# Experts of the second block summed in PSUM, an earlier first scan, and a new order of work, in a kernel of two adaptive-norm blocks on Trainium2

## The chip, the cores and the metric

The kernel runs on the 8 cores of one Trainium2 chip. Each core takes one of the 8 sequences of the batch and needs nothing from the others; the weights are the same on all. The metric is the device time in microseconds (us) of the slowest core. A core has five engines with queues of their own: TensorE (PE, matrix products into PSUM), VectorE (DVE), ScalarE (ACT), GpSimd (POOL), and SyncE (SP), which here only issues DMAs. In the rows, PEld is TensorE's loading of weights.

## The reference, cut to what matters

The input `x` has 1024 rows of 128 per core. It passes two blocks, and each block has two steps that add to `x`.

```python
h = _layernorm(x) * (1 + ca) + sa
x = x + ga * _L0_attn_ref(h, ...)      # selective scan: 256 channels x 16 states
h = _layernorm(x) * (1 + cb) + sb
x = x + gb * _L0_ffn_ref(h, ...)       # top 2 of 8 experts, and a shared one
h = _layernorm(x) * (1 + ca) + sa      # new modulation
x = x + ga * _L1_attn_ref(h, ...)      # scan: 128 channels x 16 states
h = _layernorm(x) * (1 + cb) + sb
x = x + gb * _L1_ffn_ref(h, ...)       # top 2 of 8 experts
```

The first scan's input is `xc = silu(conv4(h @ W_in) + conv_b)`, and its step width is `dt = softplus((xc @ W_x)[:, :1] @ W_dt + b_dt)`, a product of rank one. Each state goes `h = exp(dt * A) * h + dt * B * xc`. The last expert step is

```python
gates = softmax(x @ gate_w.T + gate_b); top_gates, top_idx = top_k(gates, 2)
expert_out = einsum("bsh,eoh->bseo", x, expert_w) + expert_b
return (take(expert_out, top_idx) * top_gates[..., None]).sum(axis=2)
```

All of it is float32.

## The kernel before

A core works on its 1024 rows in chunks along time: four of 256 for block 0 (`E0`) and 128, 256, 256, 256, 128 for block 1 (`E1`). Channels or states lie on the 128 partitions, time along the free axis, so that one `tensor_tensor_scan` of VectorE runs a recurrence over a chunk.

A chunk of block 0 goes this way. `stats`, `aggr`, `var_eps`, `rstd`, `shift` and `norm` normalize (the power on GpSimd, L825), `xnT` transposes on TensorE, and `hT` scales into `hA` on ScalarE. The convolution is folded into the input weights: `w_conv0` is `w_x_in0` times each of four taps, multiplied on GpSimd (L770) from a copy of the taps that one DMA has spread to all partitions (L623, tile `sums` in the trace, as it lies in the same memory). `xs0` (L1466) multiplies with them, four matmuls and a bias row for each half of the channels. `xdbl0` (L1489) makes `dt_raw`, B and C; ScalarE copies them out; `dtpre0` (L1498, L1500) multiplies the one row `dt_raw` by `w_dt` and adds the bias row. `abs0`, `softexp0`, `softln0` and `dt0` (L975 to L1180) are the softplus. `dtx0` (L839) on GpSimd is `dt * xs`. SyncE copies rows of `dt` and `dtx` to groups of partitions (`dt_rep`, `dtx_rep`, L659), eight copies each. From there run 16 steps `p` of a chunk: ScalarE makes `da` (L998), VectorE `u = dtx * B` (`product`, L1198, B from `spread_b`, L1513) and two scans into ring `h` (L1213), GpSimd multiplies by C into ring `sums` (`hc`, L855), and TensorE sums over states (`sums0`, L1533). Rings: `DP0` = 6 slots of `da`, `HP` = 4 of `h`, `SP0` = 8 of `sums`.

Block 1's scans (L1229) have their product on GpSimd (`u1`, L890). Its last step works so: `logits` (L1568, L1570), `route` on VectorE (ten small operations, L1335 to L1364) give the weight `comb1` of each expert for each row, zero for all but two. `expert1` (L1686) multiplies 128 rows with four experts at once, 128x512 into one bank of PSUM. `mix1` (L1314) on VectorE then adds, expert after expert, output times weight to `x`: 64 operations of 128x128 for the 8 tiles, each waiting for the one before on its tile. The experts' biases are weighted by a matmul with `combT1` (`bias1`, L1678) and added (L1245). `store` writes a chunk when its mixes are done.

What sets the order: each engine has a list of tasks (`PLANNED`: for each kind the places of its tasks in the engine's queue), `BANKS` says which of four PSUM banks each use takes, and `KEEP_WARM` how many idle 128x128 matmuls (L1388) TensorE runs ahead of each use; 153 in all. `WARM` and `WARM_MORE` are such matmuls at the start (L1402, L1406). The gates' rows (`mods_b`, `gate_rows`, L1424 and L1433 on TensorE; L1124 to L1144 on VectorE) are made once, and GpSimd folds them into weights.

## Time and profile before

| what | us |
|---|---|
| median of 3 runs | 319.03 (317.61 to 320.46) |
| own time of the profiled execution | 319.48 |
| its span, slowest core (core 7) | 317.80 |
| spans of the eight cores | 309.5 to 317.8 |
| busy: PE, DVE, ACT, POOL | 260.5, 250.4, 212.7, 171.8 |
| mean granted TensorE clock, core 7 | 0.861 of 2.4 GHz |

The own time is what the run took as a whole; the span reaches from the first to the last instruction in the trace, and all times of day below are counted from its start. A matmul in float32 stands as two records in the trace.

### The profile page before, as it was taken

How to read it: one execution, taken by the hardware profiler on the slowest of the kernel's cores; microseconds unless marked ns; L12 is line 12 of the kernel's file. 1: busy time of each engine (PE TensorE's matmuls, PEld its weight loads, DVE VectorE, ACT ScalarE, POOL GpSimd, SP SyncE). 2: the span in 40 equal slices, each digit the busy share in tenths (PEclk: the TensorE clock that was granted, in tenths of full speed). 3: DMA queues.
4: the chain of work that ended last, by engine and by line, in shares of the span. 5: the costliest groups of instructions: out<-in, count | busy, mean ns of one | idle time of the engine just before them, and what ended most of it. 6: DMA issues, size and time to landing. Idle time of an engine off the chain costs nothing.

```text
span 317.8 us, 5234 instructions; the slowest of 8 cores (309.5 to 317.8 us)
## 1 busy us (share of the span) xinstructions
PE 260.5 (82%) x1548; PEld 184.1 (58%) x1548; DVE 250.4 (79%) x581; ACT 212.7 (67%) x466; POOL 171.8 (54%) x230
## 2 busy tenths in 40 slices
PE   7899899996984897898679987769788954888982
PEld 7766776553762575766656776447565633557530
DVE  1120599829499999989999999988789899995486
ACT  3444689439379699799978987498977977505100
POOL 7533199149374654667666556698426779613000
PEclk9995589567599589999999999969799969597597
DMA  5595832370382038012000700010041172000000
GB/s 101 125 253 151 206 78 73 70 194 4 85 193 56 4 87 224 24 52 49 2 1 5 198 3 0 1 37 32 1 110 34 69 181 54 1 2 17 0 18 25
DMA packets 20094, 22.39 MB, mean 70 GB/s; under 512 B 2361, under 2 KB 18145, under 8 KB 19938
## 3 DMA queue, kind: packets, MB, share of 16 engines
q1 hardware_dynamic: 20066, 22.07, 27.9%
q8 instruction: 12, 0.20, 0.3%
...
HBM read 8.75 MB, written 0.72 MB: 30 GB/s over the span
## 4 chain that ended last, share of the span: by engine, by line
PE 38%; DVE 24%; ACT 14%; issue 9%; DMA 6%; POOL 4%; SPq 3%; DVEq 1%; ACTq 0%; POOLq 0%
DVE h L1213 7%; DVE sums L1229 5%; PE mm L1466 4%; DVE x L1314 4%; PE mm L1533 4%; ACT da L998 4%; ACT L908 3%; PE mm L1614 3%; DMA sums<-in_spread 2%; PE mm L1590 2%; PE b_rep L1513 2%; DVE u L1198 2%; SPq L659 2%; PE mm L1388 2%; PE mm L1498 2%
## 5 line engine op out<-in xcount | busy, mean ns | idle before, releaser
L855 POOL TENSOR_TENSOR sums<-h,c_rep 128x512 f32<-128x512 f32 x64 | 80.8, 1271 | 47.5 <-DVE h L1213 36.8
L1213 DVE TENSOR_TENSOR_SCAN h<-da,carry,u 128x256 f32<-128x256 f32 x96 | 66.8, 733 | 0.5
L998 ACT ACTIVATE da<-dt_rep,pack_mix 128x256 f32<-128x256 f32 x128 | 56.4, 498 | 11.7 <-DVE h L1213 8.6
L1388 PE MATMUL mm<-ident 128*128 128x128 f32 x306 | 43.9, 294 | 2.2 <-ACT h_act L1047 1.1
L1198 DVE TENSOR_TENSOR u<-dtx_rep,b_rep 128x512 f32<-128x512 f32 x64 | 43.6, 687 | 2.1
L1388 PEld LDWEIGHTS mm<-ident 128*128 128x128 f32 x306 | 40.1, 207 | 7.0 <-issue 3.5
L908 ACT ACT_TABLE_LOAD x23 | 29.5, 1283 | 0.4
L890 POOL TENSOR_TENSOR u<-rep 128x256 f32<-128x256 f32 (+1 forms) x24 | 21.8, 931 | 13.2 <-DMA rep<-ddx 6.9
L930 ACT ACTIVATE xn<-x,shift,rstd 128x128 f32<-128x128 f32 x32 | 14.1, 483 | 21.9 <-POOL shift L830 21.8
L1533 PE MATMUL mm<-sums,state_sum 128*32 128x256 f32 x256 | 20.8, 456 | 8.6 <-POOL sums L855 8.6
L1614 PE MATMUL mm<-pack_moe,hw 128*128 128x128 f32 x144 | 21.9, 298 | 5.7 <-DVE hw L1258 4.3
L1614 PEld LDWEIGHTS mm<-pack_moe,hw 128*128 128x128 f32 x144 | 19.4, 206 | 10.4 <-DVE hw L1258 7.4
L1213 DVE TENSOR_TENSOR_SCAN h<-da,u 128x256 f32<-128x256 f32 x32 | 20.1, 671 | 6.6 <-POOL sums L855 6.0
L1590 PE MATMUL mm<-hB,pack_moe 128*128 128x256 f32 x80 | 22.6, 413 | 1.1 <-ACT xs L956 0.6
L890 POOL TENSOR_TENSOR u<-dtx_rep,dt_rep 128x512 f32<-128x512 f32 x16 | 20.2, 1307 | 6.0 <-DVE sums L1229 6.0
L1314 DVE SCALAR_TENSOR_TENSOR x<-mm,comb,x 128x128 f32<-128x128 f32 x64 | 20.0, 346 | 1.9 <-PE mm L1686 0.7
L1229 DVE TENSOR_TENSOR_SCAN sums<-b_rep,carry,u 128x256 f32<-128x256 f32 (+1 forms) x32 | 19.6, 662 | 0.1
L1229 DVE TENSOR_TENSOR_SCAN sums<-u,carry 128x256 f32<-128x256 f32 (+1 forms) x32 | 19.6, 660 | 0.0
L1686 PE MATMUL mm<-pack_blk,hB 128*128 128x512 f32 x32 | 17.6, 667 | 2.2 <-DVE x L1314 1.4
L1546 PE MATMUL mm<-sums,state_sum 128*32 128x256 f32 (+1 forms) x160 | 12.0, 435 | 9.1 <-DVE sums L1229 9.1
L1466 PE MATMUL mm<-hA,w_conv 128*128 128x256 f32 x64 | 18.6, 441 | 0.0
L1533 PEld LDWEIGHTS mm<-sums,state_sum 128*32 128x32 f32 x256 | 7.7, 125 | 18.0 <-POOL sums L855 10.9
(179 smaller groups left out, 505.0 us busy)
## 6 DMA issues: line engine op xcount, KB each, us to landing
...
```

The lines of the kernel that those rows point to most:

```text
L855: pool.tensor_tensor(sums0[:, p % SP0, :, 0:n], h[:, p % HP, :, 0:n], v, ALU.mult).then_inc(s_hc, 1)
L890: pool.tensor_tensor(u1[:, q % UP, :, 0:n], b_rows, dtx_k.unsqueeze(1).to_broadcast([P, 2, n]), ALU.mult).then_inc(s_u1, 1)
L908: act.preload_act_table_set("natural_log_exp_and_others")
L998: ins = act.activation(da0[:, p % DP0, i, 0:n], dt_rep[:, c % 2, n * k:n * k + n], ACT.Exp, scale=a0[:, k, s:s + 1])
L1198: dve.tensor_tensor(u[:, p % UB, :, 0:n], dtx_rep[:, c % 2, n * k:n * k + n].unsqueeze(1).to_broadcast([P, 2, n]), b_rep[:, ip, :, 0:n], A ...
L1213: ins = dve.tensor_tensor_scan(h[:, p % HP, i, 0:n], da0[:, p % DP0, i, 0:n], u[:, p % UB, i, 0:n], carry0[:, ring, i:i + 1] if c else 0.0 ...
L1229: ins = dve.tensor_tensor_scan(sums1[:, q % SP1, i, 0:n], da1(q)[:, i, 0:n], u1[:, q % UP, i, 0:n], carry1[:, ring, i:i + 1] if c else 0.0 ...
L1314: ins = dve.scalar_tensor_tensor(out=x[:, i, :], in0=bank_of("expert1", c, hh, i - v.start)[:, D * e:D * e + D], scalar=comb1[:, i, ee:ee ...
L1388: pe.matmul(mm[:, b, 0:P], ident[:], ident[:], start=True, stop=True)
L1466: pe.matmul(v[:, CW * m:CW * m + n], w_conv0[:, k, P * m:P * m + P], hA[:, o:o + n], start=(k == 0), stop=False)
L1533: ins = pe.matmul(v[R * k:R * k + R, CW * m:CW * m + n], state_sum[:], sums0[:, (KPH * b + k) % SP0, i, 0:n], start=False, stop=(ip == IP ...
L1614: ins = pe.matmul(acc[:, D * i:D * i + D], src[:, P * i:P * i + P], w2[:, e, :], start=(e == 0 and i == 0), stop=(e == NE), skip_group_che ...
```

## The change

The last expert step is turned around. Instead of multiplying each expert's output by its weight on VectorE, the weights are spread to all partitions by TensorE (`cb1`: row e of `combT1`, picked by a column of the identity), VectorE multiplies the inputs `hB` by the weights of two experts at a time (`hw1`), and TensorE sums all experts and the bias in one bank (`second1`), which one addition brings to `x` (`residual_mix1`).

```diff
-            def mix1(c, hh, e):
...
-                for i in range(v.start, v.stop):
-                    ee = 4 * hh + e
-                    ins = dve.scalar_tensor_tensor(
-                        out=x[:, i, :], in0=bank_of("expert1", c, hh, i - v.start)[:, D * e:D * e + D],
-                        scalar=comb1[:, i, ee:ee + 1], in1=x[:, i, :], op0=ALU.mult, op1=ALU.add)
+            def hw1(c, j):
...
+                dve.tensor_tensor(hw[:, j % 2, :, 0:n], by_two(bank_of("cb1", c, j), n),
+                                  hB[:, A1[c]:A1[c] + n].unsqueeze(1).to_broadcast([P, 2, n]), ALU.mult).then_inc(s_hw1, 1)
+
+            def residual_mix1(c):
+                dve.wait_ge(s_sec1, 4 * c + 4)
+                add_to_x(span(3, c), bank_of("acc1", c), s_x3)
...
+            def cb1(c, j):
...
+                for e in (2 * j, 2 * j + 1):
+                    ins = pe.matmul(v[:, CW * (e % 2):CW * (e % 2) + n], ident[0:NE, e:e + 1].to_broadcast([NE, P]),
+                                    combT1[:, 0:n], start=True, stop=True)
...
+            def second1(c, j):
...
+                    for i in tiles:
+                        pe.matmul(acc[:, D * i:D * i + D], combT1[:, P * i:P * i + P], b_e1[:], start=(i == 0), stop=False,
...
+                        ins = pe.matmul(acc[:, D * i:D * i + D], hw[:, j % 2, e % 2, P * i:P * i + P], w_e1[:, e, :],
```

The lead-in: the taps come as one row of 4 KB, which TensorE spreads into PSUM (`conv0_bc`); VectorE multiplies `w_conv0` out of it. The product of `w_x0`'s first column and `w_dt` is made once (`dt_outer`), so `dtpre0` reads `xs` and no longer `xdbl`. `dtx0` is made in halves. The constants `sel_b` are made ahead of the other constants.

```diff
-WARM = 12
-WARM_MORE = 14
+WARM = 6
+WARM_MORE = 2
...
-DP0, DP1 = 6, 4
-HP = 4
-SP0, SP1 = 8, 6
+DP0, DP1 = 8, 4
+HP = 6
+SP0, SP1 = 8, 8
...
-        sums1 = sb("sums1", [P, SP1, 2, CW])
+        sums1 = sums0
...
-                    sp.dma_start(conv0_bc, w["spread"][0:n0].partition_broadcast(P)).then_inc(s_spread, 16)
+                    sp.dma_start(conv0_row, w["spread"][0:n0].unsqueeze(0)).then_inc(s_spread, 16)
...
+                for k in range(UB):
+                    pe.matmul(u[:, k].rearrange("p i t -> p (i t)"), ones_row[:, 0:P], conv0_row[:, BANK * k:BANK * k + BANK],
...
+                for k in range(H0):
+                    ins = pe.matmul(v[:, DI * k:DI * k + DI], row("w_x0_dt")[:, P * k:P * k + P], row("w_dt0"),
...
-                pe.wait_ge(s_xdbl0, c + 1)
...
+                pe.wait_ge(s_xs0, c + 1)
+                for m in range(H0):
+                    for k in range(H0):
+                        ins = pe.matmul(v[:, CW * m:CW * m + n], w_dtf[:, k, P * m:P * m + P], xs[:, c % 2, k, 0:n],
```

All of `PLANNED`, `BANKS` and `KEEP_WARM` are new; `KEEP_WARM` now has 50 matmuls. A line of it:

```diff
-        "dtx0": (13, 25, 36, 56),
+        "dtx0": (13, 14, 23, 24, 47, 48, 66, 67),
```

TensorE's queue at the start, before and then with the change (`u` and `b_rep` written from `ident` are warm-ups, `w_conv` the convolution, `w_dtf` the new product):

```order
L1402 MATMUL u<-ident 128x128 x12
L1412 MATMUL mm<-silu_c,sums 128x1 x2
L1406 MATMUL u<-ident 128x128 x14
L1453 MATMUL mm<-ident,xn 128x128 x2
L1388 MATMUL mm<-ident 128x128 x2
L1478 MATMUL mm<-hA,pack_mix 128x256 x2
L1466 MATMUL mm<-hA,w_conv 128x256 x4
```

```order
L1421 MATMUL b_rep<-ident 128x128 x6
L1446 MATMUL mm<-silu_c,sums 128x1 x2
L1427 MATMUL u<-sums,ones_row 128x512 x2
L1440 MATMUL b_rep<-ident 128x128 x2
L1487 MATMUL mm<-ident,xn 128x128 x2
L1434 MATMUL mm<-rows 128x256 x2
L1500 MATMUL mm<-hA,w_conv 128x256 x4
```

The spreading of the taps and `dt_outer` have come in ahead of the convolution, 18 warm-ups have gone, and `zs0` (L1478) has moved behind it.

VectorE's queue from the end of the softplus to the first scan, before and then with the change:

```order
L1180 SCALAR_TENSOR_TENSOR dt<-mm,dt 128x512
L1124 COPY mods<-mm 128x6
L1126 TENSOR_SCALAR mods<-mods 128x3
L1137 TENSOR_SCALAR sums<-mm 128x512
L1139 SCALAR_TENSOR_TENSOR gates<-sums,mm 128x512
L1142 TENSOR_SCALAR gates<-gates 128x512
L1144 SCALAR_TENSOR_TENSOR gates<-sums,gates 128x512
L1198 TENSOR_TENSOR u<-dtx_rep,b_rep 128x512
```

```order
L1201 SCALAR_TENSOR_TENSOR dt<-mm,dt 128x512
L1221 TENSOR_TENSOR u<-dtx_rep,b_rep 128x512
L1236 SCALAR_TENSOR_TENSOR h<-da,u 128x256 x2
L1221 TENSOR_TENSOR u<-dtx_rep,b_rep 128x512
L1236 SCALAR_TENSOR_TENSOR h<-da,u 128x256 x2
```

The modulation and the gates no longer stand between the softplus and the first product; they come some 13 products later.

VectorE's queue at the end of the program, before and then with the change:

```order
L1364 TENSOR_TENSOR comb<-pick,total 128x8
L1314 SCALAR_TENSOR_TENSOR x<-mm,comb,x 128x128 x2
L1245 TENSOR_TENSOR x<-x,mm 128x256
L1314 SCALAR_TENSOR_TENSOR x<-mm,comb,x 128x128 x2
L1245 TENSOR_TENSOR x<-x,mm 128x128
L1314 SCALAR_TENSOR_TENSOR x<-mm,comb,x 128x128 x36
```

```order
L1383 TENSOR_TENSOR comb<-pick,total 128x8
L1331 TENSOR_TENSOR hw<-mm,hB 128x512 x2
L1270 TENSOR_TENSOR x<-x,mm 128x256
L1331 TENSOR_TENSOR hw<-mm,hB 128x2x128 x4
L1270 TENSOR_TENSOR x<-x,mm 128x128
```

Forty mixes behind the last routing have become six products and two additions.

## Rows read from the trace of the kernel before

**Rows 1.** Windows: us, busy PE, PEld, DVE, ACT, POOL (instructions), clock, DMA share.

```profile
0.00:38.27 38.27, 33.48 (x151) 26.34 (x152) 7.33 (x35) 18.69 (x34) 15.36 (x44) 0.82 0.71 166
38.27:280.02 241.75, 198.83 (x1284) 140.88 (x1284) 217.35 (x445) 187.87 (x411) 152.50 (x174) 0.87 0.25 64
280.02:317.80 37.78, 28.21 (x116) 16.87 (x114) 25.69 (x103) 6.13 (x21) 3.92 (x12) 0.82 0.04 12
```

**Rows 2.** Timeline of 0 to 42 us: start us, us, engine, line, what, count.

```profile
1.93 5.49 PE L1402 MATMUL u<-ident 128*128 128x128 f32 x24 [1.93 <-POOL soft_eps L735]
...
7.64 3.37 PE L1406 MATMUL u<-ident 128*128 128x128 f32 x28
...
24.51 0.60 ACT L975 ACTIVATE dt<-mm 128x512 f32<-128x512 f32 x1 [2.08 <-PE mm L1500]
...
27.75 0.69 DVE L1180 SCALAR_TENSOR_TENSOR dt<-mm,dt 128x512 f32<-128x512 f32 x1 [9.95 <-ACT dt L985]
...
28.47 2.51 SPq L659 DMA_DIRECT2D dt_rep<-dt  x4
...
31.90 1.70 ACT L998 ACTIVATE da<-dt_rep,pack_mix 128x256 f32<-128x256 f32 x4 [2.95 <-DMA dt_rep<-dt]
...
38.27 0.69 DVE L1198 TENSOR_TENSOR u<-dtx_rep,b_rep 128x512 f32<-128x512 f32 x1
```

**Rows 3.** Waits of VectorE between 38 and 281 us: total us, times, longest.

```profile
DVE h L1213 <- POOL sums L855: 6.0, 1, 6.0
```

**Rows 4.** Windows, the columns of rows 1: where the granted clock was low.

```profile
25.00:41.00 16.00, 14.92 (x50) 11.38 (x49) 6.10 (x12) 8.90 (x17) 3.82 (x7) 0.50 0.72 170
...
55.00:69.00 14.00, 14.00 (x56) 7.64 (x54) 7.80 (x13) 5.26 (x12) 2.22 (x3) 0.51 0.51 121
```

**Rows 5.** Timeline of 42 to 75 us, columns of rows 2.

```profile
51.91 0.59 PE L1498 MATMUL mm<-xdbl,rows 1*128 1x256 f32 x2
...
57.24 3.78 PE L1466 MATMUL mm<-hA,w_conv 128*128 128x256 f32 x8
...
60.96 1.22 PE L1468 MATMUL mm<-ones_row,rows 1*128 1x256 f32 x2
```

**Rows 6.** Timeline of 0 to 42 us: the first convolution.

```profile
14.03 2.00 PE L1466 MATMUL mm<-hA,w_conv 128*128 128x256 f32 x8
...
18.51 0.69 PE L1468 MATMUL mm<-ones_row,rows 1*128 1x256 f32 x2
```

**Rows 7.** Groups by line and form: busy us, mean ns | idle before.

```profile
L908 ACT ACT_TABLE_LOAD x23 | 29.5, 1283 | 0.4
...
L1314 DVE SCALAR_TENSOR_TENSOR x<-mm,comb,x 128x128 f32<-128x128 f32 x64 | 20.0, 346 | 1.9 <-PE mm L1686 0.7
...
L930 ACT ACTIVATE xn<-x,shift,rstd 128x128 f32<-128x128 f32 x32 | 14.1, 483 | 21.9 <-POOL shift L830 21.8
...
L1258 DVE TENSOR_TENSOR hw<-h_act,mm 128x512 f32<-128x512 f32 x16 | 10.9, 680 | 2.2 <-PE mm L1600 1.6 <-issue 0.2
```

**Rows 8.** Windows of line L1314 alone, the mixes behind the last scan.

```profile
280.02:317.80 37.78, 17.19 (x56) 0.82 0.04 12
```

**Rows 9.** Timeline of 280 to 318 us, columns of rows 2.

```profile
284.28 0.43 DVE L1167 BATCH_NORM_AGGREGATE mean_var<-stats 128x2 f32<-128x6 f32 x5
...
290.72 0.17 DVE L1335 COPY lgs<-mm 128x16 f32<-128x16 f32 x1 [3.43 <-PE mm L1570]
...
305.10 10.67 DVE L1314 SCALAR_TENSOR_TENSOR x<-mm,comb,x 128x128 f32<-128x128 f32 x32 [0.46 <-PE mm L1686]
```

**Rows 10.** Chain that ended last: start us, us, what.

```profile
115.95 0.93 PE mm L1614 x8
...
183.40 0.87 PE mm L1590 x4
...
303.14 1.93 PE mm L1686 x4
```

**Rows 11.** Windows, the columns of rows 1: the slow part of the tail.

```profile
290.00:301.00 11.00, 10.97 (x38) 8.01 (x37) 5.54 (x30) 2.98 (x14) 0.00 (x0) 0.53 0.00 0
```

More of the change, by code:

```diff
@@ L106, in each @@
                 order[engine].append((name, tuple(int(k) for k in n)))
-    for name in ("first", "x", "conv0", "mix0", "rows", "x_rest", "mods", "low", "blk1", "moe0"):
+    for name in ("first", "conv0", "x", "rows", "mix0", "x_rest", "mods", "low", "blk1", "moe0"):
         order["sp"].append(("load", (name,)))
-    put("pool", "constants", "constants_rest", "w_conv0", "diag_d", "fold_out0", "fold_moe0", "w_conv1", "fold_blk1")
+    put("pool", "constants", "constants_sel", "constants_rest", "diag_d", "fold_out0", "fold_moe0", "w_conv1", "fold_blk1")
     put("act", "silu_c", "neg_a", "low_rank")
-    put("pe", "warm_up", "mods_a", "warm_more", "mods_b", "gate_rows", "low_rank")
-    put("dve", "mods_a", "mods_b", "neg_a", "gates")
+    put("pe", "warm_up", "mods_a", "conv0_bc", "dt_outer", "warm_more", "mods_b", "gate_rows", "low_rank")
+    put("dve", "mods_a", "w_conv0", "dt_outer", "mods_b", "neg_a", "gates")
     for pos in range(4):
@@ L149, in tasks @@
     each("pe", "sums1", NP1 // KPH)
-    each("dve", "mix1", N1, 2, 4)
-    for c in range(N1):
-        for hh in range(2):
-            for i in range(E1[c] // P):
-                order["pe"].append(("expert1", (c, hh, i)))
+    each("pe", "cb1 second1", N1, 4)
+    each("dve", "hw1", N1, 4)
     for f in range(2):
@@ L253 @@
-        "residual0": (75, 144, 223, 306),
-        "shared": (142, 192, 265, 353),
-        "hws": (143, 193, 268, 354),
-        "residual_moe0": (147, 195, 270, 355),
-        "product": (17, 20, 23, 26, 29, 30, 35, 38, 41, 42, 45, 49, 52, 55, 58, 61, 64, 69, 73, 80, 83,
[24 rows of a table removed]
-        "route": (89, 90, 91, 92, 93, 94, 95, 99, 100, 101, 102, 103, 156, 157, 158, 159, 160, 161, 162,
[5 rows of a table removed]
+        "mods_a": (0,),
+        "w_conv0": (4,),
+        "dt_outer": (5,),
+        "mods_b": (122,),
+        "neg_a": (6,),
@@ new lines @@
+        "warm_more": (3,),
+        "mods_b": (29,),
+        "gate_rows": (19,),
+        "low_rank": (15,),
+        "xnT": (4, 12, 14, 36, 37, 53, 98, 132, 77, 96, 122, 159, 136, 176, 188, 199, 207),
+        "xs0": (6, 7, 17, 18, 22, 25, 39, 41),
+        "zs0": (8, 16, 28, 44),
+        "xdbl0": (10, 21, 33, 42),
+        "dtpre0": (9, 20, 31, 45),
+        "out0": (34, 51, 95, 129),
+        "combT0": (52, 69, 103, 137),
+        "spread_b": (11, 13, 23, 26, 38, 49, 73, 90),
+        "sums0": (24, 27, 30, 32, 35, 40, 43, 47, 64, 76, 85, 94, 102, 112, 121, 127),
@@ L321 @@
+        "out1": (131, 164, 175, 193, 195),
+        "combT1": (152, 178, 194, 206, 215),
+        "sums1": (128, 130, 153, 160, 168, 173, 186, 190, 191, 192),
+        "cb1": (154, 155, 158, 169, 179, 180, 182, 184, 196, 197, 200, 203, 208, 209, 213, 214, 218,
+            219, 221, 223),
+        "second1": (156, 157, 163, 170, 181, 183, 185, 187, 198, 202, 204, 205, 211, 212, 216, 217, 220,
+            222, 224, 225),
+        "logits": (46, 56, 99, 133, 138, 177, 189, 201, 210),
     },
@@ L532, in wait @@
                 engine.wait_ge(s, n)
-        nt1 = [n // P for n in E1]
-        exp1_before = [2 * sum(nt1[:c]) for c in range(N1)]
-        mix1_before = [8 * c for c in range(N1)]
         def bank_use(name, args):
             c = args[-1] if args else 0
-            one = {"mods_a": (s_mods, 2), "mods_b": (s_mods, 4), "gate_rows": (s_gates, 2), "low_rank": (s_low, 1)}
+            one = {"mods_a": (s_mods, 2), "mods_b": (s_mods, 4), "gate_rows": (s_gates, 2), "low_rank": (s_low, 1),
+                   "dt_outer": (s_conv0, UB + 1)}
             if name in one:
@@ L568, in bank_use @@
                 return ("acc", args[0]), (s_x1, args[0] + 1)
-            if name == "expert1":
-                c, hh, i = args
-                return (name, c, hh, i), (s_mix1, mix1_before[c] + 4 * hh + 4)
+            if name == "cb1":
+                c, j = args
+                return (name, c, j), (s_hw1, 4 * c + j + 1)
+            if name == "second1" and args[1] == 0:
+                return ("acc1", args[0]), (s_x3, args[0] + 1)
             return None
@@ L1371, in route @@
                 ins.then_inc(s_route[f], 1)
-            run(dve, "dve", {"mods_a": mods_a, "mods_b": mods_b, "neg_a": neg_a, "gates": gates_, "stats": stats_,
+            run(dve, "dve", {"mods_a": mods_a, "w_conv0": w_conv0_, "dt_outer": dt_outer, "mods_b": mods_b, "neg_a": neg_a, "gates": gates_, "stats": stats_,
                              "aggr": aggr, "var_eps": var_eps_, "dt0": dt0, "dt1": dt1, "product": product,
@@ L1692, in _ @@
                            "second0": second0, "xz1": xz1_, "dtpre1": dtpre1, "xdbl1": xdbl1_, "cmat": cmat,
-                           "out1": out1, "combT1": combT1_, "bias1": bias1, "expert1": expert1})
+                           "out1": out1, "combT1": combT1_, "cb1": cb1, "second1": second1})
 def kernel(**inputs):
```

318 lines of the change are left out of this document (166 added, 152 removed), and 137 rows, old and new, of tables (KEEP_WARM, PLANNED).

## The prediction

> **What bounds the kernel now.** I read the busy time in three stretches first [rows 1]. The borders are two events on VectorE: its first product for a scan, at 38.27 us [rows 2], and the end of its last scan, at 280.02 us, where the third stretch begins. The reader is to see that VectorE works 217.35 of the 241.75 us between them, 90%. It is the bound there. Before 38.27 it works only 7.3 us and after 280.02 only 25.7 of 37.8: both ends are chains through all engines. So I predict three lengths and add them: lead-in, scans, tail. The profiled execution's own time is 319.48 us, a span of 317.80 and 1.68 around it; the median of the runs is 319.03, so a sum made on the profile needs no correction. In the middle stretch only 24.4 us of VectorE are idle, and the waits [rows 3] name the largest: 6.0 us for a free slot in the ring `h`, which GpSimd (L855) hands back late because it waits for the sums of TensorE. The rest are shorter waits and gaps between instructions.
>
> The second thing to read is TensorE's granted clock [rows 4]. It stood at 0.50 (1.2 GHz) from about 25 to 41 us, and again from 55 to 69 us, although TensorE was busy in that whole stretch. Before that fall it ran matmuls of one row (L1498 [rows 5], L1500). The matmuls themselves show the price: ten of the convolution and bias of one chunk take 5.2 us at 2.4 GHz (14.03 to 19.2) [rows 6] and half of them 4.9 us at 1.2 GHz (57.24 to 62.1) [rows 5], so 9.8 for all.
>
> **The change part by part: lead-in.** Before, the weights of the convolution wait for a 512 KB broadcast and for four multiplies on GpSimd, so the convolution starts at 14.03 [rows 6]. Now one row of 4 KB is loaded, TensorE spreads it, VectorE multiplies. Step by step: 6 warm-up matmuls instead of 12, which took 5.49 us [rows 2], end at 1.93 + 2.75 = 4.7. `mods_a` ends at 5.4. The spread is two matmuls of 512 columns, as many columns as the four of 57.24 [rows 5], 3.8 us at 1.2 GHz, half of it at 2.4: they end at 7.3 to 9.2. The multiplies, 0.68 each (the size of L1258 [rows 7]), give the weights 0.7 later. Beside it runs the normalization: GpSimd's constants no longer stand ahead of it, and its steps give a transposed, scaled `hA` at about 9.8 to 10.9. Now `dt_outer` stands in front: two one-row matmuls of 256 columns, 0.69 us [rows 6] to 1.22 us [rows 5] each, so the convolution starts at 10.5 to 12.7.
>
> From there: convolution 5.2 to 9.8 us. I take 7.5, half of it at the lower clock, and 12.2 as its start: 19.7. `xs` (0.6): 20.3. ScalarE then does six normalizations (0.48 each) and a table load (1.28) [rows 7], to 24.5; beside them TensorE does `zs0`, the biases and the four new matmuls with `w_dtf`, to 23.8. From the convolution's end to Abs that is 4.8 us; over `xdbl` and its one-row matmuls it was 5.3 (19.2 to 24.51 [rows 2]). Little is gained there. Abs, Exp, Ln and `dt0` took 24.51 to 28.44 [rows 2]; less the table load between them 2.65 us, so `dt` is ready at 27.1. Before, 9.8 us passed from there to the first product, because `mods_b` and the gates stood ahead of it on VectorE until 38.3 [rows 2]. Now they stand behind, `dtx` is made in halves and its first two copies go out behind the first two of `dt`. The first two landed when da began, 31.90, 3.45 us after `dt`; two issues of 0.63 later [rows 2] is 4.7, so the first product stands at 31.8. With 2.4 GHz all the way it would be 27.8 (convolution from 10.5 to 15.7, `dt` at 23.1). With 1.2 GHz all the way 38.4: convolution to 22.5, TensorE's own queue of 8.4 us to 31.0, `dt` at 33.7 and 4.7 more. All starts taken at the early end give the first, at the late end the second.
>
> The trace shows that the first 24 warm-up records took 5.49 us and the 28 after them 3.37, 0.229 against 0.120 us each [rows 2]: the array began slow and was fast once they had run. The Trainium skill (TensorE: Matmul & The Clock Gate, Part 1: The HAM clock gate) says that the throttled state is the default and activity releases it. That speaks against this change, which cuts 26 warm-ups to 8 and fills their place with one-row matmuls: by that rule alone the lead-in is nearer to 38.4 than to 27.8, and the sum would be some 5 us higher than mine; by the row alone, activity of any kind would do, and it would be lower.
>
> **Scans.** What moves on VectorE: gates and `mods_b` come in (2.8 us), four `hw1` of 128x256 (0.42) and four of 128x512 (0.68 [rows 7]) come in, 4.4; statistics of two tiles come in, 0.9; eight mixes of 0.347 go out (2.8), and of chunk 3 three operations of 0.41, 1.2. Net +4.1. Of the idle time the 6.0 us wait is the one that the change touches. Scan 15 needs ring slots, and so the first group of sums. It will be asked for at 31.8 + 14 x 1.96 (one product, two scans) + 3.3 (`dt0`, gates) - 1.3 = 61. TensorE reaches it from 28.5 through work that I count at 20 us at 2.4 GHz and 40 at 1.2 GHz: at 48.5 or 68.4. That is a wait of 0 to 7.4; midway there is none, I take 2.0. So 241.75 + 4.1 - 4.0 = 241.9. ScalarE gets two more table loads of 1.28; it works 188 of 242 us there and hides them. Keep-warm matmuls fall from 153 to 50 in the whole program; that gives TensorE time and takes activity away. The matmuls that the mix adds here, some 5 us net for chunks 0 and 1, lie beside VectorE's work; if they stood ahead of the sums in the queue they would lengthen its wait by as much, which the upper end of the wait (7.4) holds.
>
> **Tail.** Before, 56 of the 64 mixes lie behind the last scan, 17.2 us on VectorE [rows 8], one chain on `x`: from 305.10 to 315.8 it does nothing else [rows 9]. They become 12 products, 7.1 us, and the bound passes to TensorE. In order, counted from the last scan: `y1` and the routing of chunk 2 (its logits are ready now), the residual of chunk 3 and its statistics, done at 5.2. From the end of the statistics to the logits took 6.0 us before (284.71 to 290.72 [rows 9], two chunks in each other's way), I take 5.0; routing with one product between its steps 3.4, transposition and copy 1.0: `combT1` of chunk 3 at 14.6. Behind that TensorE has four `cb1` of 0.87, four `second1` of 0.93 [rows 10], 0.4 of bias, half of all that for chunk 4 and 0.8 of its logits and transposition: 12.0 us. Waits on VectorE between them: at the end cb1, product, second1 alternate, 2.4. The last sum and the store cost 2.3, as before. 14.6 + 12.0 + 2.4 + 2.3 = 31.3; I take 31.0. At 1.2 GHz, which the tail before saw for 11 of its 38 us (0.53 [rows 11]), the 12.0 doubles and hides the waits: 41.
>
> Sum: 31.8 + 241.9 + 31.0 = 304.7, and 1.7 around it: **306.4 us**, 4% less than before.
>
> **The rivals.** *All goes well*: 2.4 GHz in the lead-in (27.8), the 6.0 us wait gone and 4 us of the small ones with the deeper rings (8 `da0`, 6 `h`): 235.9, tail 29: 292.7 + 1.7 = 294.4. For it: the rings are larger. Against: the clock row above. *The tail gives nothing*: TensorE takes what VectorE saves, tail 37.8: 313.2 (at 41, 316.4). For it: each expert costs two passes on TensorE instead of one (0.87 and 0.93 for two experts of a chunk, against 0.97 for the same columns once [rows 10]), and before, this clock fell in the tail. Against: VectorE's 10.7 us at the end go. *The lead-in gives nothing*: 1.2 GHz all through, 38.4, and the wait of 7.4: 247.3; with 31.0 and 1.7 318.4, no change. *Slower*: TensorE stays at 1.2 GHz in lead-in and tail, because half the warm-ups and two thirds of the keep-warm matmuls are gone: 38.4 + 247.3 + 41 + 1.7 = 328.4. It decides from the point where the convolution, the `w_dtf` matmuls and chunk 3's mix all run at 0.50. Against it: before, the clock came back at 41 and at 69 us, within or right behind stretches of 128-row matmuls [rows 4]. The change may also miss its word in part: VectorE's share of the mix falls from 20.0 us [rows 7] to 11.5, not to nothing, and if `hw1` ran slower than L1258 the tail would show it.
>
> **How the numbers follow.** Chances: forecast 0.54, all goes well 0.22, tail gives nothing 0.10, lead-in gives nothing 0.09, slower 0.05. About 1% is what a measurement of this kernel can tell from no change, 315.8 to 322.2. Faster: the first three but the upper end of the third, 0.86; within: the fourth and that end, 0.09; slower 0.05. The range leaves out the slower case, half of the fourth, and a small part of the best: 294 to 317.
>
> **What would show it.** In the profile after: first product of a scan on VectorE at 31.8 (27.8 to 38.4); convolution start at 12.2; mean duration of the first warm-ups 0.23 us per record and the convolution's duration between 5.2 and 9.8; last scan at 273.7; from there 31 us, with VectorE idle in it and TensorE busy; longest wait of a scan on GpSimd 2 us. Wrong: a first product after 36, a stretch of scans over 250, which would mean that waits unknown to the old order have come, or a tail over 36.

## The result, and the profile after

The changed kernel took 346.01 us (median of 4 runs, 344.54 to 347.11), the kernel before 319.55 beside it. The ratio is 1.082, with a 95% interval of 1.076 to 1.087: 8% slower, where I had forecast 4% faster (306.4) and a range up to 317.

The slowest core is core 5, its span 342.80 us, the execution's own time 344.54. The borders are those of [rows 1]: the first product, and the end of the last scan, now at 292.37. The windows of the changed kernel, with the columns of [rows 1]:

```profile
0.00:30.29 30.29, 24.00 (x78) 15.86 (x79) 6.63 (x33) 16.87 (x28) 12.86 (x41) 0.81 0.64 154
30.29:292.37 262.08, 213.78 (x1241) 150.21 (x1240) 223.52 (x451) 195.08 (x425) 154.77 (x181) 0.81 0.25 64
292.37:342.80 50.43, 47.80 (x188) 39.22 (x188) 16.68 (x59) 4.92 (x18) 2.56 (x8) 0.53 0.03 10
```

The lead-in shrank from 38.3 to 30.3. The scans grew from 241.8 to 262.1, and the tail from 37.8 to 50.4. In the tail VectorE works 16.7 us, 9 less than before, as intended. But TensorE is busy for 47.8 of 50.4 us, at a granted clock of 0.53: it is the bound, at half speed. Three windows of the same view show how long such stretches are now:

```profile
268.00:285.00 17.00, 17.00 (x65) 12.00 (x65) 10.50 (x17) 6.77 (x18) 8.44 (x11) 0.50 0.05 13
292.00:316.00 24.00, 23.42 (x95) 18.88 (x96) 10.00 (x39) 3.56 (x13) 2.56 (x8) 0.51 0.02 5
319.00:342.00 23.00, 21.49 (x81) 18.18 (x81) 5.65 (x19) 0.65 (x3) 0.00 (x0) 0.50 0.03 9
```

The engine had hardly a gap in them, and ran at 1.2 GHz all the same. Read in windows of 1 us, the clock is low for about 157 us of the span, against about 86 before. The chain that ended last, in order of time, names what TensorE was busy with:

```profile
297.29 3.71 PE mm L1717 x8
300.99 0.85 PE mm L1728 x4
301.85 2.00 PE mm L1733 x8
...
304.28 2.00 PE mm L1717 x4
...
308.38 2.00 PE mm L1733 x8
310.38 2.00 PE mm L1717 x4
312.38 3.56 PE mm L1733 x16
...
316.19 0.37 ACT combT L1102
...
320.32 3.71 PE mm L1733 x16
324.03 3.71 PE mm L1717 x8
...
340.53 0.29 DVE x L1270
```

L1717 is the gate broadcast `cb1`, L1733 `second1`, L1728 its bias; down to 315.94 they are those of chunk 2. I had priced them at 0.87 for four records and 0.93 for eight, at 2.4 GHz [rows 10]. Here they take 2.00 each. The line of ScalarE is the copy that makes `combT1` of chunk 3 ready, the point that I had set at 14.6 us after the last scan; it ends at 24.2. The groups by line and form say the same of all of them (busy us, mean ns | idle before):

```profile
L1733 PE MATMUL mm<-pack_blk,hw 128*128 128x128 f32 x128 | 30.1, 412 | 0.7 <-DVE hw L1331 0.7
...
L1717 PE MATMUL mm<-combT,ident 8*128 8x256 f32 x48 | 20.8, 594 | 0.3 <-ACT combT L1102 0.2
...
L1717 PE MATMUL mm<-combT,ident 8*128 8x128 f32 x32 | 7.1, 368 | 0.0
```

The form is what to look at: `8*128` is a matmul that contracts over 8 partitions, that is, over 8 rows of its operands. VectorE's waits between 30 and 293 us (answering to [rows 3]):

```profile
DVE hw L1331 <- PE mm L1717: 7.6, 6, 3.6
DVE lgs L1354 <- PE mm L1606: 5.0, 2, 4.8
DVE u L1221 <- DMA dtx_rep<-dtx: 5.0, 1, 5.0
DVE h L1236 <- ACT da L1006: 4.0, 2, 2.3
```

No wait for GpSimd's `sums`, of 6.0 us before, is among them. Instead VectorE waits for the broadcasts, with the last scans queued behind it, for the logits, and for ScalarE. (The third line is the wait ahead of the first product.) In the lead-in, the timeline over which the forecast went step by step (columns of [rows 2]):

```profile
11.39 3.78 PE L1500 MATMUL mm<-hA,w_conv 128*128 128x256 f32 x8
...
15.10 0.76 PE L1502 MATMUL mm<-ones_row,rows 1*128 1x256 f32 x2
...
15.79 2.00 PE L1500 MATMUL mm<-hA,w_conv 128*128 128x256 f32 x8
...
24.62 0.69 DVE L1201 SCALAR_TENSOR_TENSOR dt<-mm,dt 128x512 f32<-128x512 f32 x1 [9.56 <-ACT dt L993]
...
30.29 0.70 DVE L1221 TENSOR_TENSOR u<-dtx_rep,b_rep 128x512 f32<-128x512 f32 x1 [4.97 <-DMA dtx_rep<-dtx]
```

One core can mislead (the kernel before has cores from 309.5 to 317.8), so the experiments are compared by means over the eight cores of the profiled execution, and by the median time (that of before was 318.8 to 320.0 beside them). Layer 0 (the scans of block 0) reaches from the first product to the start of the last one, layer 1 (those of block 1) from there to the start of the last scan, the tail from there to the end. A ratio below is that to the kernel before, measured beside it, and what follows in parentheses is its 95% interval.

| kernel | time, us | first product | layer 0 | layer 1 | tail |
|---|---|---|---|---|---|
| before | 319.6 | 36.5 | 163.9 | 73.7 | 39.2 |
| changed | 346.0 | 31.6 | 172.9 | 84.9 | 49.9 |
| `a_rows128z` | 319.1 | 32.2 | 173.1 | 78.6 | 31.6 |
| `a_direct` | 319.9 | 32.3 | 172.8 | 79.2 | 31.5 |
| `a_rows32z` | 340.9 | 32.2 | 173.5 | 81.0 | 46.0 |
| `a_keep4` | 353.2 | 31.8 | 173.3 | 93.1 | 50.8 |
| `a_keepb` | 364.0 | 33.4 | 181.2 | 93.2 | 48.8 |
| `b_nokeep` | 329.8 | 39.2 | 166.3 | 78.3 | 39.9 |
| `b_mix8` | 349.3 | 36.7 | 162.5 | 78.3 | 64.8 |
| `b_mixd` | 325.3 | 36.5 | 162.2 | 74.6 | 45.0 |
| `b_mixe` | 321.8 | 36.7 | 162.0 | 84.6 | 31.9 |
| `b_mixf` | 326.2 | 36.3 | 162.8 | 85.4 | 36.6 |
| `z_warm` | 319.0 | 32.4 | 171.9 | 79.3 | 31.2 |
| `z_gates` | 322.4 | 36.4 | 171.4 | 78.3 | 31.2 |
| `z_warm_gates` | 324.8 | 37.0 | 172.3 | 78.8 | 31.5 |
| `z_wgr` | 328.6 | 37.1 | 173.1 | 78.5 | 31.7 |
| `z_act` | 319.3 | 32.4 | 173.2 | 78.0 | 31.6 |
| `z_keepb` | 337.4 | 32.6 | 178.5 | 86.0 | 33.2 |
| `z_row` | 324.8 | 31.8 | 178.5 | 78.1 | 31.3 |

### The profile page after: what moved, and what is told of

Read it like the earlier page. It is cut to its first block and busy times, and to the rows that moved or that the text cites. A ratio compares the mean times of both kernels' runs of the same rounds, so it can differ in the third digit from the quotient of the medians.

```text
span 342.8 us, 5150 instructions; the slowest of 8 cores (330.9 to 342.8 us)
## 1 busy us (share of the span) xinstructions
PE 285.6 (83%) x1506; PEld 205.3 (60%) x1506; DVE 246.8 (72%) x540; ACT 216.9 (63%) x470; POOL 170.2 (50%) x230
## 5 line engine op out<-in xcount | busy, mean ns | idle before, releaser
L862 POOL TENSOR_TENSOR sums<-h,c_rep 128x512 f32<-128x512 f32 x64 | 81.0, 1280 | 55.9 <-DVE h L1236 32.3
L1331 DVE TENSOR_TENSOR hw<-mm,hB 128x512 f32<-128x512 f32 (+1 forms) x20 | 11.7, 585 | 30.4 <-PE mm L1717 28.7
L1733 PE MATMUL mm<-pack_blk,hw 128*128 128x128 f32 x128 | 30.1, 412 | 0.7 <-DVE hw L1331 0.7
L1733 PEld LDWEIGHTS mm<-pack_blk,hw 128*128 128x128 f32 x128 | 26.5, 308 | 5.1 <-issue 3.9
L1717 PE MATMUL mm<-combT,ident 8*128 8x256 f32 (+1 forms) x80 | 27.9, 503 | 0.3 <-ACT combT L1102 0.2
L1628 PE MATMUL mm<-hB,pack_moe 128*128 128x256 f32 x80 | 24.9, 448 | 2.0 <-ACT h_act L1055 1.9
L1500 PE MATMUL mm<-hA,w_conv 128*128 128x256 f32 x64 | 22.4, 511 | 0.0
L1571 PE MATMUL mm<-sums,state_sum 128*32 128x256 f32 x256 | 18.2, 404 | 5.0 <-POOL sums L862 5.0
L1717 PEld LDWEIGHTS mm<-combT,ident 8*128 8x128 f32 x80 | 18.6, 273 | 6.2 <-issue 3.0
L1628 PEld LDWEIGHTS mm<-hB,pack_moe 128*128 128x128 f32 x80 | 16.6, 226 | 6.2 <-ACT h_act L1055 3.2
L1500 PEld LDWEIGHTS mm<-hA,w_conv 128*128 128x128 f32 x64 | 15.9, 258 | 6.5 <-issue 3.6
```

The lines of the kernel that those rows point to most:

```text
L862: pool.tensor_tensor(sums0[:, p % SP0, :, 0:n], h[:, p % HP, :, 0:n], v, ALU.mult).then_inc(s_hc, 1)
L1500: pe.matmul(v[:, CW * m:CW * m + n], w_conv0[:, k, P * m:P * m + P], hA[:, o:o + n], start=(k == 0), stop=False)
L1628: ins = pe.matmul(v[:, CW * k:CW * k + n], w1[:, 2 * j + k, :], hB[:, A0[c]:A0[c] + n], start=True, stop=True)
L1717: ins = pe.matmul(v[:, CW * (e % 2):CW * (e % 2) + n], ident[0:NE, e:e + 1].to_broadcast([NE, P]), combT1[:, 0:n], start=True, stop=True)
L1733: ins = pe.matmul(acc[:, D * i:D * i + D], hw[:, j % 2, e % 2, P * i:P * i + P], w_e1[:, e, :], start=False, stop=(e == NE - 1), skip_grou ...
```

## Experiments: what slowed TensorE

Three theories were set against each other. Theory A: the broadcasts over 8 rows let the clock stay low. Theory B: the loss of keep-warm matmuls, 153 to 50, does. Theory C: it is the doubled work of TensorE and the new order, and the clock is a bystander.

**Broadcast from the token-major weights** (`a_direct`).

```diff
-                pe.wait_ge(s_combT1, c + 1)
+                pe.wait_ge(s_route[1], NR1 * (c + 1))
...
-                    ins = pe.matmul(v[:, CW * (e % 2):CW * (e % 2) + n], ident[0:NE, e:e + 1].to_broadcast([NE, P]),
-                                    combT1[:, 0:n], start=True, stop=True)
+                    for i in range(n // P):
+                        o = CW * (e % 2) + P * i
+                        ins = pe.matmul(v[:, o:o + P], comb1[:, A1[c] // P + i, e:e + 1].to_broadcast([P, P]), ident[:],
+                                        start=True, stop=True)
```

> The changed kernel with the gate broadcast made straight from the token-major weights: a column of them repeated 128 times is the stationary operand, the identity streams through; 128 live rows, twice as many matmuls of half the columns, and no wait for the transposition and its copy. Theory A: as with 128 rows of replicated weights, time 313-326, the tail at 2.4 GHz for most of it. Theory B: 342-352, clock 0.50 in the tail as before. Theory C: 342-352; where the wait for the transposition was what counted, 335-342.

Measured: 319.91 us, ratio to before 1.001 (0.997 to 1.004). That is 26 us less than the changed kernel, all of it in layer 1 and the tail. A is supported, but not yet shown: with the 8 rows went also the wait for the transposed weights `combT1`, and each broadcast became two of half the columns.

**No keep-warm in the kernel before** (`b_nokeep`).

```diff
-KEEP_WARM = (0, 0, 2, 0, 4, 1, ...
+KEEP_WARM = (0,) * 158
```

> The kernel before with its 153 keep-warm matmuls taken out (warm-ups of the lead-in kept), nothing else. Theory B: time at granted 0.50 rises from 86 us towards the 157 of the changed kernel, time 335-350. Theory A: these matmuls hold up single stretches only; 320-328, low time under 120 us. Theory C: 317-321, as they do no work.

329.81, ratio 1.034 (1.029 to 1.040), the clock low for about 166 us. The keep-warm matmuls are worth 10 us there, but with more low time than the changed kernel it is 16 us faster than that: the length of the low time alone does not set the time. Its tail hardly changed.

**Four more keep-warm matmuls ahead of each pair of broadcasts** (`a_keep4`).

```diff
                 keep_warm(bank[name])
+                if name[0] == "cb1":
+                    for _ in range(4):
+                        pe.matmul(mm[:, bank[name], 0:P], ident[:], ident[:], start=True, stop=True)
```

> The changed kernel with four more keep-warm matmuls (128 rows, 128 columns) ahead of each of the 20 pairs of gate broadcasts, whose 8 rows stay. Theory B: the clock of the tail returns to 2.4 GHz; the 80 added matmuls (0.11 to 0.14 us a record there, two records each) cost 17 us of TensorE in all and the time falls to 325-338. Theory A in its strict form (8-row matmuls hold the clock low by themselves): the clock stays at 0.50, and the added 0.275 us records lengthen the tail by 7 to 20: 352-368. If A and B both hold in part, the clock rises for parts and the time is 338-352.

353.23, ratio 1.107 (1.101 to 1.114). The clock did rise, to 0.79 over the last 52 us of the slowest core, after 0.53:

```profile
299.00:351.00 52.00, 49.39 (x284) 42.06 (x284) 17.32 (x60) 5.02 (x18) 2.57 (x8) 0.79 0.03 10
```

So, against the strict form of A, matmuls over 8 rows do not hold the clock low whatever stands between them. But the added matmuls (96 records, 15.0 us in these 52) take what the clock gives, and more: the tail is 50.8. As a cure, B fails.

**Only the rows** (`a_rows128z`).

```diff
-        combT1 = sb("combT1", [NE, CW])
+        combT1 = sb("combT1", [128, CW])
...
+                pool.memset(combT1[:], 0.0).then_inc(s_const, 1)
...
+                if c == 0:
+                    act.wait_ge(s_const, N_CONST)
...
-                act.copy(combT1[:, 0:E1[c]], bank_of("combT1", c)[0:NE, 0:E1[c]]).then_inc(s_combT1, 1)
+                act.copy(combT1[0:NE, 0:E1[c]], bank_of("combT1", c)[0:NE, 0:E1[c]]).then_inc(s_combT1, 1)
...
-                    ins = pe.matmul(v[:, CW * (e % 2):CW * (e % 2) + n], ident[0:NE, e:e + 1].to_broadcast([NE, P]),
+                    ins = pe.matmul(v[:, CW * (e % 2):CW * (e % 2) + n], ident[0:128, e:e + 1].to_broadcast([128, P]),
```

> The changed kernel with the gate broadcast contracting over 128 rows: the mixing weights lie in the first 8, zeros in the other 120, and the selecting operand is 128 rows of the identity. Number, order, columns and waits of all matmuls are those of the changed kernel; the result is the same. This takes apart the two things that differed in the version made straight from the token-major weights (346 -> 319.9 us), which also had no wait for the transposition. Theory A (the 8 rows keep the clock at 1.2 GHz): 317-325, low time 157 -> under 95 us, tail under 36. Theory D (it was the wait for the transposition and its copy that went): 340-348, clock 0.50 in the tail as before. Theory E (the clock answers to non-zero data, not to rows): 340-348 too, with the waits unchanged.

319.09, ratio 0.997 (0.994 to 1.000), 27 us less than the changed kernel. Nothing on TensorE but the rows differs, and they do no arithmetic that counts; beside it there is one filling with zeros on GpSimd, with the other constants at the start, and a wait for it. The slowest core's windows (the last one is the tail):

```profile
34.20:286.70 252.50, 197.53 (x1238) 139.27 (x1238) 223.29 (x451) 194.90 (x425) 154.70 (x181) 0.87 0.26 66
286.70:317.60 30.90, 28.09 (x188) 24.23 (x188) 16.68 (x58) 5.02 (x18) 2.56 (x8) 0.92 0.05 16
```

The tail holds the same 188 records as that of the changed kernel, in 30.9 us instead of 50.4, the clock at 0.92 instead of 0.53. Its groups by line and form:

```profile
L1736 PE MATMUL mm<-pack_blk,hw 128*128 128x128 f32 x128 | 18.1, 284 | 0.8 <-DVE hw L1334 0.7
...
L1720 PE MATMUL mm<-combT,ident 128*128 128x256 f32 x48 | 11.9, 384 | 0.3 <-ACT combT L1105 0.2
```

384 ns instead of 594 for the broadcast, and 284 instead of 412 for the matmuls between them, whose form had not changed. The number of instructions, their columns and their order are the same, so C is out for these 27 us. The wait for the transposition (theory D) and the data (E: zeros do as well as weights) are out too. A is shown, in this form: the 8 rows of the broadcasts, in this mixture of matmuls, let the clock stay low.

**32 rows** (`a_rows32z`; the same diff with 32 in place of 128).

> The changed kernel with the gate broadcast over 32 rows (8 of weights, 24 of zeros). The runs so far: 8 rows 346, 128 rows 319. If the clock follows the rows in proportion: 335-346, the tail mostly at 1.2 GHz. If it needs only some more than 8: 318-325.

340.92, ratio 1.072 (1.062 to 1.082). The tail's window on the slowest core:

```profile
290.00:338.00 48.00, 45.50 (x170) 37.32 (x168) 15.46 (x53) 4.70 (x18) 2.57 (x8) 0.55 0.03 10
```

The cores differ here more than in any other run: tails of 38.8 to 53.5 us. The first expectation came true. 32 rows are near 8 in this kernel and far from 128: a straight line between the tails of 8 and 128 rows would give 46.2, and the mean is 46.0, though three points on cores that differ so much show no law.

**The old keep-warm matmuls in the changed kernel, by name** (`a_keepb`; 153 in place of 50; those of `bias1` and `expert1` go to `cb1` of the chunk, and `KEEP_WARM` is the only line that changes).

> The changed kernel, its 8-row matmuls kept, with the 153 keep-warm matmuls of the kernel before at the claims of the same name in place of its own 50 (those of the old expert and bias matmuls at the first gate broadcasts of the chunk). Theory B (the lost keep-warm matmuls are the cause): 318-328. Theory A (the rows of the gate broadcasts): the stretch of layer 0 gains at most 3 us, the tail stays at 0.50; 338-348.

364.01, ratio 1.136 (1.128 to 1.144). Both expectations missed on the far side: layer 0 and layer 1 each lost 8 us, the tail gained 1. The lost keep-warm matmuls are not the cause of the long tail: they are back, and it stays at 48.8.

**The mix alone in the kernel before**, over 8 rows (`b_mix8`) and over 128 (`b_mixd`, broadcasts as in `a_direct`). `cb1`, `hw1`, `second1` and `residual_mix1` stand where `bias1`, `expert1` and `mix1` stood; up to the first mix nothing moves. The beginning, on TensorE and on VectorE:

```diff
-combT1(0) bias1(0) expert1(0,0,0) expert1(0,1,0)
+combT1(0) cb1(0,0) cb1(0,1) second1(0,0) cb1(0,2) second1(0,1) cb1(0,3) second1(0,2) second1(0,3)
...
-residual_bias1(0) scan1(14,1) scan1(15,0) scan1(15,1) mix1(0,0,0) ... mix1(0,1,3)
+hw1(0,0) scan1(14,1) scan1(15,0) scan1(15,1) hw1(0,1) hw1(0,2) hw1(0,3) residual_mix1(0)
```

> The kernel before with the new expert mix alone: gate broadcasts over 8 rows, products on VectorE, experts and bias summed in PSUM, at the places of the old mixes; lead-in, scans and keep-warm as before. Theory A: the tail at 1.2 GHz, 37.8 -> 46-52 us, stretch of scans +1 to +6; 326-338. Theory C (the new order of the scans does most of the harm): 312-322.

> The same with the gate broadcasts over 128 live rows, straight from the token-major weights. Theory A: the tail keeps 2.4 GHz for most of it and ends 3 to 7 us sooner than before: 311-317, below both kernels. If the mix on TensorE brought nothing even at the full clock (the rival in the prediction), 318-322.

349.32, ratio 1.091 (1.086 to 1.097), and 325.28, ratio 1.016 (1.010 to 1.022). The 8 rows cost 20 us of tail in this order too, 64.8 against 45.0. Both expectations missed, that of `b_mix8` by 11 us on the far side. Layer 0 keeps its old length, so the mix is not what lengthens it. But the tail of `b_mixd`, in my plain order, is 6 us longer than before, even at a clock of 0.96 over the last 44 us of the slowest core:

```profile
278.00:322.00 44.00, 39.86 (x316) 36.70 (x315) 20.21 (x67) 6.24 (x21) 3.92 (x12) 0.96 0.04 11
```

The mix on TensorE, put where the old one stood, does not shorten the tail by itself.

## Experiments: why it stops at 319

With 128 rows the tail is 31.6, close to the 31.0 forecast. Layer 0 is still 9.2 us longer than before, and layer 1 4.9. On core 5 layer 0 stands so, in the kernel before and then in `a_rows128z`:

```profile
36.50:198.00 161.50, 137.97 (x892) 99.10 (x891) 151.24 (x285) 130.53 (x263) 103.78 (x114) 0.93 0.28 71
```

```profile
31.80:206.50 174.70, 138.98 (x788) 95.21 (x787) 155.06 (x290) 135.51 (x273) 103.61 (x116) 0.85 0.26 66
```

This core's difference, 13.2 us, is larger than the mean. Of it 3.8 are work of VectorE, and 9.4 are idle time. Two waits make up almost all of the latter, neither of which this core had before over 0.2 us: 5.0 for logits and 4.1 for `da`. What that looks like in the timeline of `a_rows128z` (core 4):

```profile
101.64 2.00 PE L1503 MATMUL mm<-hA,w_conv 128*128 128x256 f32 x8
...
104.30 0.60 ACT L965 ACTIVATE xs<-mm 128x512 f32<-128x512 f32 x1 [4.40 <-PE mm L1505]
...
113.03 3.78 PE L1541 MATMUL mm<-xs,w_dtf 128*128 128x256 f32 x8
...
117.51 0.18 DVE L1357 COPY lgs<-mm 128x18 f32<-128x18 f32 x1 [4.91 <-PE mm L1609]
```

ScalarE waits 4.4 us for the convolution of chunk 3, with the scale of `hB` queued behind it, and VectorE then 4.9 us for the logits, which stand behind the `w_dtf` matmuls of chunk 3 at 1.2 GHz. All of the next but the last two are edits of `a_rows128z`.

**The warm-ups back** (`z_warm`).

```diff
-WARM = 6
-WARM_MORE = 2
+WARM = 12
+WARM_MORE = 14
```

> On the version with the gate broadcast over 128 rows (319.1 us): the warm-up matmuls of the lead-in back at 12 and 14 as in the kernel before (in place of 6 and 2). If the cut of the warm-ups costs, the first two convolutions (8.6 us at 1.2 GHz in that version) return to 5.2 and the first product comes from 32.2 (mean of the cores) to 28-30: 314-317. If it was free, as I had forecast (any activity does), their own time is added: first product 33-35, 319-322.

319.01. The first two halves of the convolution run in 2.0 us each, not 3.8, but start 2.8 us later. First product 32.4 against 32.2: the cut of the warm-ups was free. That is the second expectation, whose 33 to 35 for the first product was somewhat late.

**The gates' operations into VectorE's wait ahead of the first product** (`z_gates`), **with the warm-ups too** (`z_warm_gates`), **and with two pairs of scans ahead of the first routing** (`z_wgr`).

```diff
+for engine, behind, names in (("pe", ("xdbl0", (0,)), ("gate_rows", "mods_b")),
+                              ("dve", ("dt0", (0,)), ("gates", "mods_b"))):
+    order[engine] = [one for one in order[engine] if one[0] not in names]
+    k = order[engine].index(behind) + 1
+    order[engine][k:k] = [(name, ()) for name in names]
...
+moved = [("scan0", (33, 0)), ("scan0", (33, 1)), ("product", (35,)), ("scan0", (34, 0)), ("scan0", (34, 1))]
+order["dve"] = [one for one in order["dve"] if one not in moved]
+k = order["dve"].index(("product", (34,))) + 1
+order["dve"][k:k] = moved
```

> On the same version: the four gate operations and the two on the modulation moved on VectorE from the stretch of scans (4.6 + 0.3 us, where VectorE is the bound) into the 5.0 us in which it waits for the first copy of dtx ahead of its first product; their matmuls on TensorE behind the first xdbl, where it sits idle for 3 us. If the +9 us of layer 0 in the new order are such moved work: layer 0 173.1 -> 168-169, the first product at most 1 later, 314-317. If something else sets layer 0 (TensorE's clock, the wait for the logits): under 1 us gained, 318-320.

> Both of these together: 310-314 if the two gains are real and add up, 314-317 if one of them is, 318-322 if neither.

> Both together, and two pairs of scans and a product of layer 0 moved ahead of the first routing on VectorE, whose logits it now waits 4.9 us for behind the w_dtf matmuls at 1.2 GHz. If that wait is a loss of its own: 3 to 4.9 us less than with both alone. If TensorE then waits for the routing instead (mixing weights, experts of layer 0), the wait comes back behind it: within 1.5 us.

322.38, 324.82 and 328.56 (ratios 1.014, 1.021, 1.022). In the stretch of scans these operations take, by the groups of `a_rows128z`:

```profile
L1168 DVE SCALAR_TENSOR_TENSOR gates<-rep,gates 128x512 f32<-128x512 f32 x1 | 1.6, 1635 | 0.0
...
L1166 DVE TENSOR_SCALAR gates<-gates 128x512 f32<-128x512 f32 x1 | 1.4, 1400 | 0.0
```

Moved, they take 0.69 and 0.43, but what stands behind them on TensorE waits. Timeline of VectorE in `z_gates`:

```profile
30.24 0.69 DVE L1170 TENSOR_SCALAR rep<-mm 128x512 f32<-128x512 f32 x1 [3.66 <-PE mm L1479]
...
31.69 0.43 DVE L1175 TENSOR_SCALAR gates<-gates 128x512 f32<-128x512 f32 x1
...
32.15 0.69 DVE L1177 SCALAR_TENSOR_TENSOR gates<-rep,gates 128x512 f32<-128x512 f32 x1
...
36.58 0.69 DVE L1233 TENSOR_TENSOR u<-dtx_rep,b_rep 128x512 f32<-128x512 f32 x1 [1.69 <-PE b_rep L1563]
```

The first product waits for `spread_b` (L1563), which stands behind `mods_b` on TensorE, and that behind a bank that VectorE frees with the gates. 4.2 us lost, 1.7 gained in layer 0. The routing's move gained nothing: the wait for the logits fell from 4.9 to 2.0, and the waits for experts and residuals behind it grew.

**ScalarE's Silu of chunks 1 and 3 behind some `da`** (`z_act`).

```diff
+for one, behind in ((("xs0", (1,)), ("exp0", (7, 1))), (("xs0", (3,)), ("exp0", (35, 1)))):
+    order["act"].remove(one)
+    order["act"].insert(order["act"].index(behind) + 1, one)
```

> On the version with 128 rows: on ScalarE the Silu of chunks 1 and 3, which stand waiting 1.8 and 4.4 us for a convolution at 1.2 GHz with a table load on each side, moved behind five and four of the da activations that VectorE needs sooner. If these waits carry the loss of layer 0 (DVE waits for da 4.1 us, for the logits 4.9): 2 to 6 us less, 313-317. If the chain of the chunk only gets later by as much: 318-321.

319.26, no change, as the second expectation has it, and layer 0 stays at 173.2.

**The old keep-warm matmuls with 128 rows** (`z_keepb`), **and the old form of `dt` for chunks 2 and 3** (`z_row`; `dtpre0(2)` then stands behind `xdbl0(2)`).

```diff
-"dtpre0": dtpre0,
+"dtpre0": lambda c: dtpre0_row(c) if c >= 2 else dtpre0(c),
```

> On the version with 128 rows: the 153 keep-warm matmuls of the kernel before at the claims of the same name, in place of 50. With the 8-row broadcasts this gave 364 us, 18 above the changed kernel. If it lost there because TensorE had become the bound of the tail at 1.2 GHz: 317-323 here. If the keep-warm matmuls stand in TensorE's way in the new order by themselves (layer 0 181, layer 1 93 in that run): 332-342.

> On the version with 128 rows (319.1 us): dt of chunks 2 and 3 of layer 0 in the form of the kernel before (eight one-row records of 256 columns from the row of xdbl in place of the biases and the eight w_dtf records, 2.0 us at 2.4 GHz and 3.8 at 1.2); chunks 0 and 1 as changed. The 4.9 us in which VectorE waits for the logits of chunk 0 stand right behind the w_dtf matmuls of chunk 3. If these carry layer 0's loss: layer 0 173 -> 167-170, 313-316. If the new order loses there whatever stands in it: layer 0 within 1.5 of 173, 318-321.

337.44, ratio 1.058 (1.042 to 1.075), and 324.78, ratio 1.027 (1.019 to 1.036). Both lengthen layer 0 to 178.5. So the 103 further keep-warm matmuls at the old places cost 18 us here as they did with 8 rows. They raised the mean granted clock of the cores to 0.90 to 0.92, so a low clock in layer 0 is not by itself what makes it long. The new form of `dt` does not carry the loss either: without it VectorE's wait for the logits is 0.6, but it waits 7.6 for residuals (core 5).

**The old lead-in and layer 0, the new order of layer 1** (`b_mixe`), **and chunk 1's mix some seven scans sooner** (`b_mixf`; the expectation miscounts them as ten); both over 128 rows as in `a_direct`. Against `b_mixd`, VectorE's order near the end of the scans, and then that of `b_mixf` (`b_mixe` also has 12 keep-warm matmuls fewer in this part):

```diff
+scan1(36,0) hw1(1,0) hw1(1,1) scan1(36,1) scan1(37,0) hw1(1,2) scan1(37,1) hw1(1,3) scan1(38,0)
...
-scan1(39,1) hw1(1,0) stats(3,2) stats(3,3) hw1(1,1) cy(4)
+scan1(39,1) cy(3) residual_mix1(1) route(1,2,0) ... route(1,2,9) cy(4)
```

```diff
+scan1(29,0) hw1(1,0) hw1(1,1) scan1(29,1) scan1(30,0) scan1(30,1) hw1(1,2) scan1(31,0)
```

> The mix on TensorE over 128 live rows in the kernel before, whose lead-in, layer 0 and keep-warm stay; the work of layer 1 from the first mix on stands in the changed kernel's order (chunk 1's mix and chunk 2's statistics ahead of the last scans, the mixes of chunks 2 to 4 between their routings). If the losses of the changed kernel ahead of the tail (layer 0 +9 us, layer 1 +5 on the mean of the cores) come from its order and lead-in, and the tail's gain (39.2 -> 31.6) from the mix once the clock holds: first product 36.5, layer 0 164, layer 1 74-77, tail 31-34: 307-313. If the shorter tail only hands the wait back into the scans (the chunk 1 work now inside them): 314-319.

> As the version of before with the mix over 128 live rows (321.75 us: layer 0 162.0, layer 1 84.6, tail 31.9, first product 36.7), but chunk 1's mix ten scans earlier (between scans 29 and 32 instead of 36 and 37), so that TensorE has time for it before VectorE asks. If the 11 us that layer 1 lost there are the waits of VectorE at the end of the scans (8.3 us for the gate broadcasts, 3.4 for out1, 2.3 for the logits): layer 1 75-78, time 309-314, faster than both kernels. If they are the work as such, wherever it stands: 318-322.

321.75 against 319.61 before, and 326.15, ratio 1.025 (1.019 to 1.032). The tail is 31.9 as in the new order, and layer 1 gives all of it back, 84.6 for 73.7. VectorE's waits in layer 1 of `b_mixe`:

```profile
DVE hw L1342 <- PE mm L1711: 8.3, 5, 4.1
DVE mm L1328 <- PE mm L1694: 3.4, 2, 2.0
```

Placed earlier, in `b_mixf`, these waits were 1.1 and 2.9, but others took their place (3.5 us of scans with no releaser to be seen, 1.6 of `hw`), and the tail grew. So the place of chunk 1's mix alone is not the cause, and what is stays open. No version here is faster than the kernel before.

## Why the prediction was wrong

**Lead-in, 31.8 forecast, 30.3 measured: close, each step to `dt` a little too dear.** The convolution was to start at 12.2 and started at 11.4. It ran at the mixed clock as taken (3.78 and 0.76, then 2.00 and 0.69). `dt` was to end at 27.1 and ended at 25.3. From there to the first product I had 4.7, and it took 5.0. The sentence that the warm-ups' loss speaks against the change was not borne out: with them back (and 128 rows) the first product came no sooner.

**Scans, 241.9 forecast, 262.1 measured: wrong.** A stretch over 250 was named as the mark of waits unknown to the old order, and they came; the tail over 36, the other mark that came, is below. The wait on GpSimd, of which I had kept 2.0 us midway between 0 and 7.4, was gone. Three sizes were off. The gates and `mods_b` at 2.8 us take 4.6, since two of them ran at 1.3 to 1.6 us beside the scans. The waits for the broadcasts, which I had placed beside VectorE's work "some 5 us net", stood in front of it, because their `hw1` stand ahead of scans in VectorE's queue and TensorE ran at 1.2 GHz: with 128 rows layer 1 is 6.3 us shorter. The rest, 9 us in layer 0 and 5 in layer 1 on the mean of the cores, stays with 128 rows. In layer 0 it shows as VectorE's waits for logits (5.0 on core 5) and `da` (4.1). This is the failed step of this part: I had set the new order's waits equal to the old one's but for one, without a reason. The old layer 0 keeps 162 with the mix on TensorE, so the loss belongs to the new lead-in and order of layer 0. Which part of it is open: gates are 1.7 us of it; more keep-warm matmuls, the old form of `dt`, and other places of the routing and of the Silu were each tried and did not shorten it. The 5 us of layer 1 are open too.

**Tail, 31.0 forecast, 50.4 measured: the step that failed most.** The mechanism (VectorE's 17.2 us of mixes go, the bound passes to TensorE) was right, and at 2.4 GHz the sum was near: 30.9 on the slowest core with 128 rows. The terms that were mis-sized are two. The 12.0 us of TensorE's work behind `combT1` of chunk 3, with 2.4 of waits, took 23.9 (316.6 to 340.5), and 13.3 with 128 rows. The 14.6 us ahead of it took 24.2, and 15.2 with 128 rows. In these 14.6 I had no term for chunk 2's `cb1`, bias and `second1`. By the chain they take 16.1 us of TensorE there, in front of the logits and the transposition that the next step needs; at 128 rows they take 8.3, and fit beside the steps that I had priced. I priced `cb1` and `second1` at 2.4 GHz [rows 10], and held against the slow case that the clock had come back in stretches of 128-row matmuls, without asking how many rows `cb1` has. I had written that the clock fell behind matmuls of one row [rows 4, 5], and did not carry it to 8.

**The slower rival** foresaw 1.2 GHz in the tail and gave it 0.05. Its cause was wrong: the warm-ups, put back, changed nothing, and keep-warm matmuls, where they raised the clock, cost more than that gave. Its price of 41 doubled the 12.0 us and was right there (23.9), but left the 14.6 ahead of them as they were, which grew by 9.6. The chance was too small, as the rows before the change had shown the clock low behind matmuls of one row [rows 4, 5].

The Trainium skill (TensorE: Matmul & The Clock Gate, Part 1: The HAM clock gate) says that the throttled state is the default and that activity releases it. The run without keep-warm matmuls agrees: the clock was low for about 166 us there instead of about 86. I had read activity as busy time, and there the measurement decides otherwise: TensorE busy for 23.4 of 24 us (292 to 316) had a clock of 0.51. By this rule alone I had put the lead-in nearer to 38.4 than to 27.8; it took 30.3, the nearer to 27.8.
